# Experts ordered by row count on the chip, and widths of their own for each place in that order

**Trace summary.** How to read it: one execution, slowest core, us unless ns; L and a number is a source line. 1 busy time by engine, 2 the same in 40 slices (tenths; PEclk the granted TensorE clock), 3 DMA queues, 4 the chain that set the end, 5 groups by cost and what they waited for, 6 DMA issues and landing times.

```text
span 535.8 us, 10627 instructions
## 1 busy us (share of the span) xinstructions
PE 487.7 (91%) x2505; PEld 359.5 (67%) x2505; DVE 300.8 (56%) x829; ACT 186.6 (35%) x398; POOL 300.6 (56%) x249
## 2 busy tenths in 40 slices
PE   1899999999999997999999999999899999999920
PEld 1536446364456653878889889888788788989710
DVE  8565848558488213544455555654566555646425
ACT  0122212222121011334445545544555444545300
POOL 5001067677677760157767656577557556868540
PEclk9999999999999999999999999999999999999975
DMA  5868969579725983689899999999999996755379
GB/s 169 268 194 308 333 217 322 192 260 311 256 104 143 385 338 89 161 200 205 198 247 236 236 245 236 268 242 194 258 231 241 249 222 135 129 101 85 36 182 324
DMA packets 88187, 117.22 MB, mean 219 GB/s; under 512 B 14464, under 2 KB 74288, under 8 KB 88112
## 3 DMA queue, kind: packets, MB, share of 16 engines
q1 hardware_dynamic: 56288, 59.28, 36.1%
q0 software_dynamic: 21840, 30.18, 27.3%
q10 hardware_dynamic: 9984, 26.74, 16.3%
HBM read 78.88 MB, written 39.16 MB: 220 GB/s over the span
## 4 chain that ended last, share of the span: by engine, by line
PE 80%; issue 5%; DVE 5%; DMA 4%; POOL 4%; ACT 1%; POOLq 1%; SPq 1%; DVEq 0%
PE bank L1139 27%; PE bank L1165 10%; PE bank L1166 10%; PE bank L1107 6%; PE bank L932 5%; PE bank L998 5%; POOL slot_rows L502 3%; PE bank L1015 3%; PE bank L961 2%; PE bank L1077 2%; PE bank L1030 1%; PE bank L942 1%; PE bank L972 1%; DMA cw<-acc 1%; DMA acc<-OH,sids 1%
## 5 line engine op out<-in xcount | busy, mean ns | idle before, releaser
L519 POOL DMA_INDIRECT acc<-sil,sids x64 | 97.6, 1524 | 70.3 <-ACT sil L618 38.5
L502 POOL DMA_INDIRECT slot_rows<-ctok,sli x96 | 97.7, 1018 | 57.6 <-DVE sli L718 29.2
L519 POOL DMA_INDIRECT acc<-OH,sids x63 | 96.1, 1525 | 53.0 <-issue 34.6
L894 DVE TENSOR_TENSOR hh<-sg,bank 48x384 f32<-48x384 f32 x64 | 35.6, 556 | 58.7 <-ACT sg L605 49.4
L618 ACT ACTIVATE sil<-bank,wcol 128x256 f32<-128x256 f32 x64 | 29.7, 473 | 50.9 <-PE bank L1166 50.0
L618 ACT ACTIVATE OH<-bank,wcol 128x256 f32<-128x256 f32 x64 | 29.7, 473 | 48.0 <-PE bank L1166 46.9
L603 ACT ACTIVATE sg<-bank 128x384 f32<-128x384 f32 x64 | 31.4, 490 | 39.6 <-PE bank L1139 39.0
L1107 PE MATMUL bank<-ident,cw 128*128 128x128 f32 x276 | 41.1, 275 | 4.1 <-DVE xgT L868 2.5
L1077 PE MATMUL bank<-cTs,sgus 128*128 128x512 f32 (+1 forms) x96 | 42.3, 594 | 0.5 <-ACT base L550 0.5
L1107 PEld LDWEIGHTS bank<-ident,cw 128*128 128x128 f32 x276 | 34.2, 142 | 12.2 <-issue 6.1
L896 DVE TENSOR_TENSOR hh<-sg,bank 128x384 f32<-128x384 f32 x64 | 35.5, 554 | 2.2
(11 more groups left out here) (238 smaller groups left out, 946.4 us busy)
## 6 DMA issues: line engine op xcount, KB each, us to landing
cw<-in_cW SPq DMA_DIRECT2D x64, 256.0 KB, 4.1
cw<-slot_rows SPq DMA_DIRECT2D x94, 136.0 KB
cw<-in_wblk ACTq DMA_DIRECT2D x12, 496.0 KB, 4.1
slot_rows<-blank SPq DMA_DIRECT2D x72, 68.0 KB, 3.4
acc<-zrow POOLq DMA_DIRECT2D x2, 2048.0 KB
cw<-acc SPq DMA_DIRECT2D x8, 512.0 KB, 5.9
wb<-in_wblk ACTq DMA_DIRECT2D x6, 496.0 KB, 4.4
bd<-in_wblk ACTq DMA_DIRECT2D x6, 496.0 KB
```

Source lines behind the costliest of these rows:

```text
L502: pool.indirect_dma_start(slots_d, bass.IndirectOffsetOnAxis(sli[:, g % 2, k, t:t + 1], 0), ctok[:, g % 2, t, :], None, bounds_check=SLOTS ...
L519: pool.indirect_dma_start(acc[u % 2], bass.IndirectOffsetOnAxis(sids[0:rows, u % SR, j:j + 1], 0), yo[u % UE][0:rows, j, :], None, bounds_ ...
L894: v.tensor_tensor(hh[0:FT, u % 2, 1, :], sg[0:FT, 1, :], bank[4][CU:CU + FT, 0:CAP], ALU.mult).then_inc(s_hh, 1)
```

**Starting point.**

| | before |
|---|---|
| median of 3 runs | 535.97 us (534.73 to 537.5) |
| the profiled execution's own time | 537.5 us |
| its span in the trace | 535.8 us |
| TensorE matmul busy | 487.7 us (91% of the span) |
| VectorE busy | 300.8 us (56%) |
| ScalarE busy | 186.6 us (35%) |
| GpSimd busy | 300.6 us (56%) |
| mean granted clock of TensorE | 0.975 of 2.4 GHz |

**Task.**

```python
# 2048 tokens x 256; 64 experts, 6 for each token, at most C = 384 rows for an expert
scores = softmax(x @ gate_w.T)
topk_w, topk_idx = top_k(scores, 6)
topk_w = topk_w / topk_w.sum(-1)
...
buf = zeros((E, C, D)).at[se, pos_c].add(where(valid, x[st], 0))   # rows of each expert
g = einsum('ecd,efd->ecf', buf, w_gate)      # F = 176
u = einsum('ecd,efd->ecf', buf, w_up)
eo = einsum('ecf,edf->ecd', silu(g) * u, w_down)
y = zeros_like(x).at[st].add(eo[se, pos_c] * (sw * valid))
return y + (silu(x @ sh_gate.T) * (x @ sh_up.T)) @ sh_down.T
```

**Change tried.** On VectorE the 60 experts from place 4 on are sorted by row count, by the instruction that gives the eight largest of a row, once for the largest and once for the smallest; even places take the large experts, odd places the small ones, and the last place the smallest of all. Experts 0 to 3 keep their places. A fourth row of `facts` holds the number of the expert of each place, which SyncE and ScalarE read to address rows and weights. Each place has its own list of widths; where a place cannot have over 256 rows, the branch for a third block is left out. The gate block of a step waits for the silu of the step before, the other two blocks for its products, each for its own. ScalarE waits for the products before it writes `sg`. The first expert's copies of transposed rows stand ahead of the last piece of the shared expert, and the clearing of the short weights' places stands ahead of the sort.

```diff
 UL = 8
 E1 = E + UL
-WIDTHS4 = [160, 216, 280, CAP]
-WIDTHS5 = [144, 184, 248, 312, CAP]
-USED, UNUSED, LANDED = range(3)
+KEY = 256
+HIGH = KEY * 512
+FREE = E - UE
+def rank_of(e):
+    if e == E - 1:
+        return FREE - 1
+    k = (e - UE) // 2
+    return FREE - 2 - k if e % 2 else k
+def most_rows(e):
+    return CAP if e < UE else min(CAP, N * TOPK // (rank_of(e) + 1))
+def widths(e):
+    if e < UE:
+        return [144, 184, 248, 312, CAP]
+    p = (FREE - rank_of(e) - 0.5) / FREE
+    mean = N * TOPK / E
+    usual = mean + mean / 3 * (p ** 0.135 - (1 - p) ** 0.135) / 0.1975
+    top = most_rows(e)
+    return sorted({min(top, max(H, round((usual + more) / 8) * 8)) for more in (-8, 8, 32)} | {top})
+USED, UNUSED, LANDED, EXPERT = range(4)
 READ = 4
...
         slots_d = nc.dram_tensor("slot_rows", [E1 * SPACED, RW], F32).ap()
+        by_expert = slots_d.rearrange("(e s) d -> e s d", s=SPACED)
         acc = [nc.dram_tensor(f"acc{j}", [N, D], F32).ap() for j in range(2)]
...
             sp.wait_ge(s_const, 3)
-            sp.wait_ge(s_flags, 2)
-            get = notes(sp)
+            sp.wait_ge(s_flags, 3)
+            get, first = notes(sp), notes(sp)
...
             sp.wait_ge(s_x1p, 2 * G)
             for e in range(UE, NW):
-                weights(sp, e, e)
+                weights(sp, first(EXPERT, e, e), e)
             for g in range(G):
                 sp.wait_ge(s_scat[g], 16 * TOPK * TG)
             def loads(e, u):
                 def load(j, rows):
-                    sp.dma_start(xg[0:rows, u % UE, j, :], slots_d[bass.ds(e * SPACED + j * P, rows), :]).then_inc(s_xg[u % UE], 16)
-                used = get(USED, e, u)
+                    sp.dma_start(xg[0:rows, u % UE, j, :], by_expert[bass.ds(expert, 1), j * P:j * P + rows, :].rearrange("a p d -> p (a d)")).then_inc(s_xg[u % UE], 16)
+                used, expert = get(USED, e, u), get(EXPERT, e, u)
                 sp.wait_ge(s_unused[u % UN], (16 // UN) * (e - u % UN + UN))
...
             pool.tensor_copy(identb[:, :], ident[:, :]).then_inc(s_const, 1)
-            pool.wait_ge(s_dve0, 1)
+            pool.wait_ge(s_bias0, 1)
             pool.memset(zrow[:, :], 0.0).then_inc(s_const, 1)
...
                     hidden(g + 1)
+            def tokens(e, u):
+                act.wait_ge(s_xp, 2 * (e + UE) + 1)
+                act.activation(xgT[u % UE][:, 0, :], bank[0][:, 0:CAP], ACT.Copy).then_inc(s_xs, 1)
             mixed(0)
             hidden(0)
             for g in range(G):
                 group(g)
             for g in range(G):
                 for c, (lo, n) in enumerate(SCH):
+                    if g == G - 1 and c == 2:
+                        tokens(0, 0)
                     act.wait_ge(s_sh, len(SCH) * g + c + 1)
...
                         base_rows(G - 1)
-            def tokens(e, u):
-                act.wait_ge(s_xp, 2 * (e + UE) + 1)
-                act.activation(xgT[u % UE][:, 0, :], bank[0][:, 0:CAP], ACT.Copy).then_inc(s_xs, 1)
             def step(e, u, first=False):
+                if not first:
+                    act.wait_ge(s_hh, 2 * e)
                 act.wait_ge(s_gu, 3 * e + 1)
...
                     tokens(e + 2, u + 2)
                 if not first and e - 1 < E - NW:
-                    weights(act, e - 1 + NW, (u - 1) % NW)
+                    weights(act, get(EXPERT, e - 1 + NW, u - 1 + NW), (u - 1) % NW)
...
-            tokens(0, 0)
+            act.wait_ge(s_flags, 3)
+            get = notes(act)
             tokens(1, 1)
...
                 dve.wait_ge(s_fl, steps[0])
+            def in_order():
+                part = [OH[:, :, :].rearrange("p k n -> p (k n)")[:, i * E:(i + 1) * E] for i in range(6)]
+                key, rest, place, ids, count = part[0:5]
+                top, low = part[5][:, 0:E // 2], part[5][:, E // 2:E]
+                flink(v.tensor_scalar(ids, iota64[:, :], -1.0, float(E), ALU.mult, ALU.add))
+                flink(v.scalar_tensor_tensor(key, unused[:, 0:E], float(KEY), ids, ALU.mult, ALU.add))
+                flink(v.tensor_copy(place[:, 0:UE], key[:, 0:UE]))
+                flink(v.memset(key[:, 0:UE], 0.0))
+                flink(v.tensor_scalar(rest, key, -1.0, float(HIGH), ALU.mult, ALU.add))
+                flink(v.memset(rest[:, 0:UE], 0.0))
+                for r in range(FREE // 16 + 1):
+                    v.max(top[:, 8 * r:8 * r + 8], key)
+                    flink(v.max(low[:, 8 * r:8 * r + 8], rest))
+                    if r < FREE // 16:
+                        v.scalar_tensor_tensor(key, key, top[:, 8 * r + 7:8 * r + 8], key, ALU.is_lt, ALU.mult)
+                        flink(v.scalar_tensor_tensor(rest, rest, low[:, 8 * r + 7:8 * r + 8], rest, ALU.is_lt, ALU.mult))
+                v.tensor_copy(place[:, UE:E:2], top[:, 0:FREE // 2])
+                v.tensor_scalar(place[:, UE + 1:E - 1:2], low[:, 1:FREE // 2], -1.0, float(HIGH), ALU.mult, ALU.add)
+                flink(v.tensor_scalar(place[:, E - 1:E], low[:, 0:1], -1.0, float(HIGH), ALU.mult, ALU.add))
+                whole = count.bitcast(I32)
+                flink(v.tensor_scalar(whole, place, 1.0 / KEY, 0.1, ALU.mult, ALU.add))
+                flink(v.tensor_copy(unused[:, 0:E], whole))
+                flink(v.scalar_tensor_tensor(ids, unused[:, 0:E], float(-KEY), place, ALU.mult, ALU.add))
+                flink(v.tensor_scalar(iota64[:, :], ids, -1.0, float(E), ALU.mult, ALU.add))
+                flink(v.tensor_scalar(e_off[:, 0:E], iota64[:, :], float(SPACED), None, ALU.mult))
+            def make_room():
+                dve.wait_ge(s_hp, DC * G)
+                dve.wait_ge(s_cp, TG * G)
+                dve.wait_ge(s_pair, 2 * G)
+                for t in wt_later:
+                    last = v.memset(t, 0.0)
+                last.then_inc(s_wz2, 1)
             dve.wait_ge(s_fl, 1)
+            make_room()
+            in_order()
             v.tensor_scalar(facts[:, USED, 0:E], unused[:, 0:E], 1.0, None, ALU.max).then_inc(s_flags, 1)
+            v.tensor_copy(facts[:, EXPERT, 0:E], iota64[:, :]).then_inc(s_flags, 1)
             v.tensor_tensor(facts[:, UNUSED, :], unused[:, :], e_off[:, :], ALU.add).then_inc(s_flags, 1)
...
             v.tensor_scalar(last_wait[:, :], seen[:, E - 2:E], 16.0, 16.0, ALU.mult, ALU.add).then_inc(s_flags, 1)
-            dve.wait_ge(s_hp, DC * G)
-            dve.wait_ge(s_cp, TG * G)
-            dve.wait_ge(s_pair, 2 * G)
-            for t in wt_later:
-                last = v.memset(t, 0.0)
-            last.then_inc(s_wz2, 1)
             dve.wait_ge(s_base, 2 * G)
             shared_add(0)
+            def tokens(e, u):
+                dve.wait_ge(s_xp, 2 * (e + UE) + 2)
+                v.tensor_copy(xgT[u % UE][:, 1, :], bank[1][:, 0:CAP]).then_inc(s_xv, 1)
             for g in range(1, G):
                 for c in range(len(SCH)):
+                    if g == G - 1 and c == 2:
+                        tokens(0, 0)
                     shared_hidden(g, c)
                 if g < G - 1:
                     shared_add(g)
-            def tokens(e, u):
-                dve.wait_ge(s_xp, 2 * (e + UE) + 2)
-                v.tensor_copy(xgT[u % UE][:, 1, :], bank[1][:, 0:CAP]).then_inc(s_xv, 1)
...
             dve.wait_ge(s_hz, 1)
-            tokens(0, 0)
             slots(0, 0)
...
                     pe.wait_ge(s_xv, e)
                 pe.sem_inc(s_tick, 1)
-                with pe.If(used > 2 * P):
-                    for c in range(DC):
-                        turn(c, 2)
-                with pe.Else():
-                    pe.sem_inc(s_tick, 1)
+                if most_rows(e) > 2 * P:
+                    with pe.If(used > 2 * P):
+                        for c in range(DC):
+                            turn(c, 2)
+                    with pe.Else():
+                        pe.sem_inc(s_tick, 1)
                 for c in range(DC):
...
                     pe.wait_ge(s_xv, e + 1)
                 if not first:
-                    pe.wait_ge(s_hh, 2 * e)
+                    pe.wait_ge(s_sg, 2 * e - 1)
                 pe.sem_inc(s_tick, 1)
                 def gate_up(n):
                     for o, w, m in ((2, g_first, FR), (4, rest, CU + FT), (3, u_first, FR)):
+                        if not first and o != 2:
+                            pe.wait_ge(s_hh, 2 * e - 1 if o == 4 else 2 * e)
                         for c in range(DC):
                             ins = mm(bank[o][0:m, 0:n], w(b, c), xgT[u % UE][:, c, 0:n], start=c == 0, stop=c == DC - 1)
                         ins.then_inc(s_gu, 1)
-                def by_widths(widths):
-                    if len(widths) == 1:
-                        gate_up(widths[0])
+                def by_widths(each):
+                    if len(each) == 1:
+                        gate_up(each[0])
                         return
-                    mid = len(widths) // 2
-                    with pe.If(used > widths[mid - 1]):
```

(25 more changed lines are left out.)

**Outcome.** New time over old: 1.0252, so slower.

The changed kernel takes 551.61 us (median of 12 executions, 545.16 to 555.35) against 536.92 us before (12 executions, 534.73 to 539.52): 1.0252 times the time, with a 95% interval of 1.0218 to 1.0286. It is slower by 14 to 15 us, where 520 us was forecast.

The account below looks back on a forecast made before the run. The prediction took TensorE, through the experts' gate and up matmuls, to bound the kernel. Padding 12 us, earlier token copies 2 and the end 3, less 1 for the sort's stall, made 16 us, to 520 us, range 513 to 528 us.

Parts of the forecast that it names:

- The step that failed: Experts' stage: TensorE sets the pace, its gate and up matmuls holding 27% of the chain of waits, 144.7 us.
- The strongest way to the other side: Experts: widths missed eat the 12 us, sort and register reads delay every step: 540 us; slower by over 0.5%: 0.04.
- Padding: Gate and up matmuls: 60 experts save about 20 columns each at 10 ns a column, 12 us; 10 to 15 left.
- Waits by block: Experts' matmuls: separate waits for each block are worth little, except at the last expert; no size of their own given.
- The start: Before the experts: the sort's TensorE stall loses 1 us; earlier token copies remove most of a 2.49 us wait, winning 2.
- The end: Last expert, now smallest: narrow gate and up set, no stall before it, short scatter; about 3 us won.

**Why the prediction was wrong.**

**What it said.** 520 us, range 513 to 528 us, with 0.91 on faster. Measured: 551.61 us against 536.92 us, 1.0252 times the time (1.0218 to 1.0286).

**The main cause** is the turn-taking of the tables of sums. A place is an expert's position in the order of the 64. GpSimd adds each expert's output rows to one of two tables in DRAM, even places to one, odd places to the other, by one indirect DMA (a scatter) for each block of up to 128 rows, and an expert's first scatter waits until the earlier ones on its table have landed. The change puts every large expert at an even place. So in places 4 to 19 one table gets three scatters for each expert and the other table one (24 and 8 in all, 18 and 17 before). The cycle of the first is two steps of 1.86 us between scatters, a landing of 6.3 us and 1.2 us to start again: 11.2 us for a pair of experts, where TensorE took 9.4 us. From the first scatter of place 4 to that of place 20 it took 89.3 us, before 77.8. From place 20 to 40, where each expert has about two scatters either way, the pair still took 10.1 us against 8.8, with landings of 6.9 us on the even table (before 5.8). TensorE ran ahead until it was 26 us before the scatters and then stood still, 13.9 of 90 us from 310 to 400 us against 4.1 us before. Two runs show it. With only the order within every second pair turned round, so that both tables take large and small experts in turn, the kernel took 527.75 us, 23.9 us less. With four tables and eight buffers for scaled rows instead of two and four, and two of the tables left out of the output, it took 522.95 us, and the stage of the experts shrank by 29.4 us (296.2 to 266.8), while four tables took only 2.4 us from the same stage of the kernel before.

**The step that failed** was the first: that TensorE sets the pace in the experts' stage, read from the 27% of the chain of waits that its gate and up matmuls held, so that time taken from them shortens the kernel. That held for the kernel before, but only just, and said nothing of how near the next chain was. Before the change a table was free for 1.4 to 1.9 us on the mean between its experts in places 4 to 39, where a restart takes 1.1 to 1.2 us; in 17 of these 36 turns it was free no longer than a restart. There was 0.2 to 0.7 us of room for a pair, and a table with more scatters or longer landings had to overrun it. The prediction did not speak of the scatters of the experts but for the last. As busy time they look harmless (193.6 us of GpSimd before and 193.5 us after, in a stage of some 290 us), but the landings between them are no engine's busy time. The strongest way to the other side that the forecast named, widths missed and the sort and register reads delaying every step, is not what happened: with all of it kept, the two kernels above took 523 and 528 us.

**Padding: 12 us expected.** The forecast took about 20 columns off each expert's gate and up matmuls. The mean width fell by 15.3, from 219.9 to 204.6 columns, counted from the forms of the matmuls: at 10 ns a column and 64 experts 9.8 us. Against at most 192 rows on the mean that leaves at least 12.6 columns of padding, as the estimate of 10 to 15 had it; the mean before, read as 224 columns, was too high. TensorE's matmuls were indeed busy 6.6 us less in all, but while the table set the pace this bought nothing.

**Waits by block: "worth little".** Mis-sized. With them TensorE starts the gate, the rest and the up matmuls of an expert each on its own wait, not on one wait for all. Added alone to the kernel before they gave 527.21 us, 9.3 us less than the 536.52 us of the kernel before beside them (0.9823, interval 0.9778 to 0.9868), 7.9 us of it in the experts' stage. With no table in the way, the stage with four tables went from 282.7 us before to 266.8 us after the change, 16 us: near the sum of 9.8 and 7.9. By this estimate the forecast total would have been about right if the tables had not bound, but partly by luck: padding was put too high and the waits at nearly nothing.

**The start: 1 us won net expected.** The first expert began 1.6 us later (214.1 against 212.5 us). The sort's stall of TensorE was 1.77 us, where about 2 us were forecast; the first copies of transposed rows, moved forward, did remove the wait of 2.49 us, but the first rows arrived 1.2 us later, and a wait of 1.77 us for the last shared product took its place.

**The end: 3 us expected.** From place 62 to the end it was 38.2 us before and 39.5 us after, since the scatters were behind TensorE: the first one of place 62 came 13.5 us after the start of its gate and up matmuls, not 10.0 us, and from that scatter to the end it was 26.0 us, not 28.2. Where they were not behind, with four tables, place 62 to the end went from 39.0 to 35.1 us: 4 us, near the forecast.

**What stays open.** Why the even table's landings grow to 6.9 us in places 20 to 40, where the uneven numbers of scatters are over. With every second pair turned round they took 6.3 us, and the same places 95.0 us (changed kernel 100.9, before 87.8). With four tables the same scatters landed in 5.8 us, they were no longer waited for, and it was 84.3 us. That the scatters of two experts and the next weights, released by one landing, fall together and stretch it fits the trace but is only argued. So is what the waits by block have to do with it: with the old waits the changed kernel ranged from 532 to 552 us, where with the new ones it stayed between 545 and 555 us.

**What to carry to other kernels.**

The engine that fills the chain of waits is a bound only until the next chain is reached. Before shortening its work, take each resource that serves in turn (here a table that takes one expert's additions at a time) and write down its cycle, issues plus landing plus restart; how long it stood free in each turn, above the restart, is the room that the saving has. An order that is best for one engine, large beside small, must be held against everything that is dealt out by place number: a period of two in the sizes met a period of two in the tables.

**What the runs showed of the hardware.**

- An expert's last adding scatter, of up to 128 rows of 1 KB, took 3.8 to 6.9 us on the mean of 8 to 11 places from its issue to its last increment, in the kernels before and after, where the DMA engines were 78% to 98% busy; scatters of one expert were issued every 1.86 us. From a landing to the next scatter on the same table it took at least 1.1 us.
- In the bound kernel the DMA engines fell below half busy between the bursts. Their busy tenths in 40 slices of 0.75 us from 370 to 400 us, before (one slice below 5) and then after (five, two of them 0):

```profile
DMA  8999976999996899999899699952979999979899
```

```profile
DMA  9999635977996999996174987999996007888998
```

- With two more tables cleared (4 MB more written, 376 against 251 GB/s moved from 60 to 80 us) the experts' stage began 8.5 us later in the kernel before and 4.6 us later in the kernel after.
